# Joining the negative lags of two pairs in a long convolution, and moving small work around it

## The diff under test

In 14 of 16 groups of two pairs (pairs 2 to 29) the first pair, which leads, computes only its wide products; its negative lags and narrow products move into the second pair, which follows, where the negative lags of both stand next to each other. A new semaphore counts finished wide products, a third buffer for the float32 x is added, and VectorE takes the sums of the leading pair out during the following one. The kernel rows of a body are made behind the joined negative lags. The tables are made in the first body instead of the second, the bias product goes behind the convolution, five of the twelve idle products at the start are dropped, the stores of the last rows change order, and the second stage is cut into groups of 5, 5, ..., 5, 3 units instead of 4, 5, ..., 5, 4, with two outputs computed ahead in its beginning.

```diff
-            return xc[:, q - 2, :].rearrange("p (h t) -> p h t", h=2) if 2 <= q < HELD else xf[:, q % 2]
+            if 2 <= q < HELD or q % 3 == 2:
+                return xc[:, q - 2 if q < HELD else 2, :].rearrange("p (h t) -> p h t", h=2)
+            return xf[:, q % 3]
...
-        counts = [4] + [FIVE] * ((len(units) - 8) // FIVE) + [4]
+        counts = [FIVE] * (len(units) // FIVE) + [len(units) % FIVE]
...
-                made += own if g == 1 else sorted(own, key=lambda p: p.slot != 2)
+                made += own if g in (0, 1, len(counts) - 1) else sorted(own, key=lambda p: p.slot != 2)
...
-                if h == 0:
-                    move_part(queue, C - 2 + h, g, 1)
+                move_part(queue, C - 2 + h, g, 1)
                 store_part(queue, PAIRS - 1, h, g)
-                if h == 1:
-                    move_part(queue, C - 2 + h, g, 1)
...
+        def leads(i, k):
+
+            return k % 2 == 0 and 2 <= i * PG + k < PAIRS - 2
+
+        def follows(i, k):
+            return k % 2 == 1 and leads(i, k - 1)
...
-                if i < 2:
-                    return int(i == 1 and k == PG - 1)
-                return 2 if k == 2 and i < 7 or k == 1 and i in (4, 5) else 1
+                if i == 0 or i == BODIES - 1 and k == PG - 1:
+                    return 0
+                return 2 if k == 2 and 2 <= i < BODIES - 1 else 1
...
-                    pool.wait_ge(y_done, i * GROUP + (2 * k + 1))
+                    pool.wait_ge(main_done, i * PG + k + 1)
...
-                need(act, conv_done, 2 * q - 2)
                 if q >= HELD:
+                    act.wait_ge(conv_done, 2 * q - 4)
                     copy_x(q)
+                    act.wait_ge(main_done, q - 1)
                     nc.scalar.copy(xh[:, q % 2], ps_t[:]).then_inc(xh_done, 1)
                     return
+                need(act, main_done, q - 1)
                 act.wait_ge(xf_done, q + 1)
...
-                need(act, conv_done, i * GROUP + (k // 2 * 2 - 2))
+                need(act, main_done, i * PG + k // 2 - 1)
...
-                    if pair_exists(i, k + 3) and i + k > 0:
+                    if pair_exists(i, k + 3) and i + k > 0 and not follows(i, k):
...
                             split_x(i, k + 1)
                         split_w(i, 2 * (k + 1))
+                        split_w(i, 2 * (k + 1) + 1)
                         if k % 2 == 0 and makes(i) and i + k > 0:
                             waves(i * 2 + (k // 2 + AHEAD))
-                        split_w(i, 2 * (k + 1) + 1)
                         if i + k == 0:
                             waves(AHEAD)
...
-                    if k == 2 and decays_left(i):
+                    if pair_exists(i, k + 3) and follows(i, k):
+                        load_x(i, k + 3)
+                    if k == PG - 1 and decays_left(i):
...
-            act.wait_ge(tables_done, 1)
-            nc.scalar.activation(gelu_first[:], cols[:, 0, 0:1], ACT.Gelu)
+            nc.scalar.activation(gelu_first[:], phase[:, 0:1], ACT.Gelu)
...
-                        if i + k < 2:
+                        if i + k < 2 or k % 2 == 0:
...
-                    if pair_exists(i, k + 1) and i + k > 1:
+                    if follows(i, k):
+                        keep_pair(i, k - 1)
+                    if pair_exists(i, k + 1) and i + k > 1 and k % 2 == 1:
                         split_w(i, 2 * (k + 1) + 1)
-                    keep_pair(i, k)
-                    if i == 1 and k == 0:
+                    if not leads(i, k):
+                        keep_pair(i, k)
+                    if i == 0 and k == 2:
                         tables()
-                    if i == 1 and k == 2:
-                        dve.wait_ge(bias_mm, 1)
-                        nc.vector.tensor_copy(cols[:, :, 0:2], ps_k[:, 1, 0:B].rearrange("p (q b) -> p q b", b=2)
-                                              ).then_inc(tables_done, 1)
 
             bodies_of(body1)
+            dve.wait_ge(bias_mm, 1)
+            nc.vector.tensor_copy(cols[:, :, 0:2], ps_k[:, 1, 0:B].rearrange("p (q b) -> p q b", b=2)
+                                  ).then_inc(bias_done, 1)
...
-            idle_products(8)
+            idle_products(5)
             kernels(1)
             pe.wait_ge(xf_done, 1)
             transpose_x(0, HELD - 1)
-            idle_products(4)
...
+            idle_products(2)
...
+            def negative(i, k, h):
+                first = slice(0, B) if h == 0 else slice((CH - 1) * B, CH * B)
+                nc.tensor.matmul(
+                    ps_y[(1 - h) * B:(2 - h) * B, 2 * (k % 2) + h, :].rearrange("p (m t) -> p m t", t=P),
+                    xf_of(i * PG + k)[:, h, first], lags(wf, 2 * k + h, -1, DUOS), start=False, stop=False)
+
+            def narrow(i, k, h):
+
+                for c in range(SPLIT, CH - 1):
+                    last = duo_product(i, k, h, c)
+                last.then_inc(conv_done, 1)
...
+                if leads(i, k):
+                    for h in range(2):
+                        pe.wait_ge(wl_done, i * GROUP + (2 * k + h + 1))
+                        for c in range(SPLIT):
+                            last = duo_product(i, k, h, c)
+                    last.then_inc(main_done, 1)
+                    return
+                if follows(i, k):
+                    for h in range(2):
+                        pe.wait_ge(wl_done, i * GROUP + (2 * k + h + 1))
+                        duo_product(i, k, h, 0)
+                    for n in (k - 1, k):
+                        for h in range(2):
+                            negative(i, n, h)
+                    if makes(i):
+                        kernels(i * 2 + (k // 2 + AHEAD))
+                    for h in range(2):
+                        narrow(i, k - 1, h)
+                    for h in range(2):
+                        for c in range(1, SPLIT):
+                            last = duo_product(i, k, h, c)
+                        if h == 1:
+                            last.then_inc(main_done, 1)
+                        narrow(i, k, h)
                     return
                 pe.wait_ge(wl_done, i * GROUP + (2 * k + 1))
                 for c in range(SPLIT):
-                    duo_product(0, c)
+                    duo_product(i, k, 0, c)
                 if i == 0 and k == 1:
                     kernels(AHEAD)
                 pe.wait_ge(wl_done, i * GROUP + (2 * k + 2))
-                duo_product(1, 0)
+                duo_product(i, k, 1, 0)
                 for h in range(2):
-                    negative(h)
-                for c in range(SPLIT, CH - 1):
-                    last = duo_product(0, c)
-                last.then_inc(conv_done, 1)
-                for c in range(1, CH - 1):
-                    last = duo_product(1, c)
-                last.then_inc(conv_done, 1)
+                    negative(i, k, h)
+                narrow(i, k, 0)
+                for c in range(1, SPLIT):
+                    last = duo_product(i, k, 1, c)
+                last.then_inc(main_done, 1)
+                narrow(i, k, 1)
...
                         transpose_x(i, k + 1)
-                    if k % 2 == 1 and makes(i) and i + k > 1:
-                        kernels(i * 2 + (k // 2 + AHEAD))
                     conv(i, k)
-                    if i == 1 and k == 1:
-                        pe.wait_ge(onehot_done, 1)
-                        pe.wait_ge(in_late, 48)
-                        nc.tensor.matmul(ps_k[:, 1, 0:B], bs[:], onehot[:], start=True, stop=True).then_inc(bias_mm, 1)
 
             bodies_of(body1)
+            pe.wait_ge(onehot_done, 1)
+            pe.wait_ge(in_late, 48)
+            nc.tensor.matmul(ps_k[:, 1, 0:B], bs[:], onehot[:], start=True, stop=True).then_inc(bias_mm, 1)
...
-            for n in groups[0]:
+            for n in groups[0] + groups[1][:1]:
                 hidden(n)
+            for n in groups[0][:2]:
+                outputs(n)
+            for n in groups[1][1:]:
+                hidden(n)
+            outputs(groups[0][2])
             for g, group in enumerate(groups):
+                if g == 0:
+                    continue
```

More of the change, by code:

```diff
@@ L252, in build_program @@
         bias_mm = sem("bias_mm")
+        bias_done = sem("bias_done")
         limit_done = sem("limit_done")
@@ L268, in build_program @@
         conv_done = sem("conv_done")
+        main_done = sem("main_done")
         y_done = sem("y_done")
@@ L425, in body1 @@
                         load_w(i, k + 2)
+                    if follows(i, k) and makes(i):
+                        store_kernels(i * 2 + (k // 2 + AHEAD))
                     if not (isinstance(i, int) and (i == 0 and k == 0 or i == BODIES - 1 and k == PG - 1)):
                         store_y(i - (k == 0), (k - 1) % PG)
-                    if k % 2 == 1 and makes(i):
+                    if k % 2 == 1 and makes(i) and not follows(i, k):
                         store_kernels(i * 2 + (k // 2 + AHEAD))
@@ L433, in body1 @@
```

(67 more changed lines are left out.)

## What the kernel has to compute

```python
def _L0_cond_ref(u, log_dt, C, log_A_real, A_imag, D, length):
    K = _get_kernel(log_dt, C, log_A_real, A_imag, Lq)   # 2 * Re(sum_n Ct[h,n] * exp(dtA[h,n] * l))
    kf = jnp.fft.rfft(K, n=2 * Lq)
    uf = jnp.fft.rfft(u, n=2 * Lq)
    y = jnp.fft.irfft(uf * kf[None], n=2 * Lq)[..., :Lq]
    y = y + u * D[:, None]
    return y * (jnp.arange(Lq)[None, :] < length[:, None])[:, None, :]

def _L1_cond_ref(x, session_ids, channel_counts, seq_lens, W_sess, b_sess, W2, b2):
    xm = x * cmask[:, :, None]
    h = jnp.einsum('bct,bch->bht', xm, W_sess[session_ids]) + b_sess[session_ids][:, :, None]
    h = jax.nn.gelu(h, approximate=False)
    out = jnp.einsum('bht,hs->bst', h, W2) + b2[None, :, None]
    return out * tmask[:, None, :]

x = x + _L0_cond_ref(x, ...)      # first stage
x = x + _L1_cond_ref(x, ...)      # second stage
```

## Where the time went without the edit

| What | Value |
|---|---|
| Time, median of 3 runs | 409.29 us (408.92 to 409.98) |
| Profiled execution, its own time | 408.63 us |
| Span of the profile | 406.9 us |
| TensorE busy | 387.5 us (95%) |
| VectorE busy | 282.1 us (69%) |
| ScalarE busy | 242.7 us (60%) |
| GpSimd busy | 240.6 us (59%) |
| Share of TensorE in the chain that ended last | 89% |
| Mean rate of the DMA over the span | 251 GB/s |

### Its profile

The page is one execution under the profiler, slowest core; times in us unless marked ns, Lnnn a source line. Parts: engine busy times, 40 slices in busy tenths (PEclk is TensorE's granted clock), DMA queues, the critical chain, the costliest instruction groups (busy, mean ns, idle before and its releaser), DMA issues.

```text
span 406.9 us, 6960 instructions
## 1 busy us (share of the span) xinstructions
PE 387.5 (95%) x2304; PEld 268.4 (66%) x2304; DVE 282.1 (69%) x529; ACT 242.7 (60%) x353; POOL 240.6 (59%) x208
## 2 busy tenths in 40 slices
PE   2799999999999999999999999998999999999994
PEld 1678787878888887888788878874343343433441
DVE  6889779788888989988989887450344443344434
ACT  5965653854755657637556543533677667776671
POOL 6301001035487778787888878863566677666776
PEclk9999999999999999999999999999999999999998
DMA  5589999889789789899797897935979898999725
GB/s 113 161 250 311 293 272 288 275 201 351 214 241 323 222 258 307 233 287 277 230 322 223 239 331 225 237 74 166 327 214 308 259 309 263 291 297 279 260 103 208
DMA packets 94433, 102.15 MB, mean 251 GB/s; under 512 B 9158, under 2 KB 78286, under 8 KB 94398
## 3 DMA queue, kind: packets, MB, share of 16 engines
q1 hardware_dynamic: 61838, 85.55, 68.4%
q10 hardware_dynamic: 32560, 16.16, 14.8%
HBM read 67.77 MB, written 33.85 MB: 250 GB/s over the span
## 4 chain that ended last, share of the span: by engine, by line
PE 89%; ACTq 3%; ACT 3%; issue 1%; POOL 1%; DVE 1%; DMA 1%; POOLq 0%; DVEq 0%
PE ps_y L1007 36%; PE ps_y L1089 11%; PE ps_t L1099 10%; PE ps_y L1004 8%; PE ps_y L1013 8%; PE ps_t L943 6%; PE ps_k L1089 4%; PE ps_k L1099 3%; ACTq L300 1%; POOL xin L561 1%; ACTq L572 1%; PE ps_y L943 1%; PE ps_k L950 1%; PE ps_k L974 1%; DMA xc<-xin 1%
## 5 line engine op out<-in xcount | busy, mean ns | idle before, releaser
L1007 PE MATMUL ps_y<-wh,xh 128*128 128x384 f32 (+2 forms) x320 | 109.5, 342 | 0.0
L1007 PE MATMUL ps_y<-wl,xh 128*128 128x384 f32 (+2 forms) x320 | 104.3, 326 | 0.0
L1007 PE MATMUL ps_y<-wh,xl 128*128 128x384 f32 (+2 forms) x320 | 104.1, 325 | 0.0
L530 POOL TENSOR_SCALAR tmask<-row_t,cols 128x1024 uint8<-128x1024 f16 x32 | 102.1, 3190 | 3.1
L599 ACT COPY xf<-ps_t 128x1024 f32<-128x1024 f32 x28 | 28.5, 1018 | 94.4 <-PE ps_t L943 94.4
L537 POOL TENSOR_TENSOR wb<-ws,cols 64x128 f32<-64x128 f32 x64 | 40.3, 630 | 63.5 <-DVE xin L861 35.8
L857 DVE TENSOR_TENSOR wl<-wf,wh 128x896 fp32r<-128x896 f32 x62 | 70.7, 1147 | 2.8 <-ACT wh L630 2.4
L681 ACT ACTIVATE wf<-ps_y,cols 128x512 f32<-128x512 f32 (+1 forms) x104 | 62.6, 684 | 14.1 <-PE ps_y L1089 13.6
L1007 PEld LDWEIGHTS ps_y<-wh,xl 128*128 128x128 f32 x320 | 60.1, 188 | 2.7
L1007 PEld LDWEIGHTS ps_y<-wl,xh 128*128 128x128 f32 x320 | 60.4, 189 | 1.4
L1007 PEld LDWEIGHTS ps_y<-wh,xh 128*128 128x128 f32 x320 | 60.3, 188 | 1.5
(11 more groups left out here) (153 smaller groups left out, 464.1 us busy)
## 6 DMA issues: line engine op xcount, KB each, us to landing
wf<-kr SPq DMA_DIRECT2D x31, 1024.0 KB, 7.2
xcd<-xin SPq DMA_DIRECT2D x126, 128.0 KB, 5.7
out<-xin SPq DMA_DIRECT2D x31, 512.0 KB, 5.2
xin<-in_x ACTq DMA_DIRECT2D x116, 128.0 KB, 5.7
wl<-xcd SPq DMA_DIRECT2D x16, 512.0 KB, 4.8
xc<-xcd SPq DMA_DIRECT2D x14, 512.0 KB, 4.4
xin<-in_x SPq DMA_DIRECT2D x12, 128.0 KB, 3.1
wf<-kr SPq DMA_DIRECT2D x4, 256.0 KB, 4.4
```

The costliest lines, as they stand in the source:

```text
L530: nc.gpsimd.tensor_scalar(tmask[:, q, :], row_t[:], cols[:, q, 3:4], None, ALU.is_lt).then_inc(tmask_done, 1)
L1007: last = nc.tensor.matmul(dst, v[:, xs, h, cols], lags(w, (2 * k + h) % 4, c, duos), start=(c == 0 and t == 0), stop=False)
```

## Timing with the edit

Faster: a run takes 1.4% less time than it did.

The kernel takes 403.6 us (median of four runs, 403.35 to 403.81) against 409.27 us before in the same comparison. The ratio is 0.9858, with a 95% interval from 0.9846 to 0.987: about 5.8 us are gained (5.7 us by the two medians). The span of the profiled execution falls from 406.9 to 401.4 us.

The account below looks back on a forecast made before the run. TensorE was taken to bound the first stage. Gains of 4.9 (joining), 0.6 (start), about 1 and 0.3 us (second stage) sum to 6.8 us, giving 402.5 us; small new waits make it 403.1 us, range 401.3 to 406.5 us.

Parts of the forecast that it names:

- The joining: First stage: grouping two pairs' half-width negative lags pays one entry and exit (0.35 us) instead of two, 14 times: 4.9 us gained.
- Idle products: At the start: dropping five of twelve idle products gains 0.6 us, limited by low weights that VectorE finishes at 21.28 us.
- the bound of 1.3 us: At the start: the most that dropping five idle products could give, by the 2.33 us of the first eight.
- The second stage: Second stage regrouped: about 1 us gained at its start, where TensorE waits for Gelus, and 0.3 us at its end.
- a fuller beginning: Start of the second stage: two outputs brought forward and the third slot filled should fill about 1 us of TensorE's waiting.
- a shorter last group: End of the second stage: a shorter last group leaves GpSimd less behind, 0.3 us gained.
- The other side: Convolution: VectorE late in the shorter leading pair, 14 following pairs wait 0.7 us each, 9.8 us added, 412.5 us; called unlikely.
- the half microsecond estimated: Leading pair of two: VectorE's slack, some 0.5 us, estimated by adding up the usual lengths of its operations.
- small waits: Whole kernel: small new waits make 403.1 us likelier than the summed 402.5 us.

## Review

### Why the prediction was right, and where it was not

The main cause of the measured 5.8 us is the joining of the negative lags of two pairs, which shortened the convolution by 5.3 us. TensorE loses time when it changes between products of full output width (128 columns of the array) and of half (64): the first half-width passes cost 0.15 us more than those in a run, and the full-width passes behind them 0.20 us more. Joining two pairs does this once instead of twice, 14 times. Putting only full-width passes between the two pairs' negative lags, with the same number of products in the same precision, took most of the gain away again: the kernel took 408.41 us, 0.29% below the kernel before instead of 1.42% below, which is 4.6 us (3.7 to 5.5 us by the two intervals). The steps of 15.97 and 15.61 us in the two traces give 14 x 0.36 = 5.0 us. The Trainium skill, "TensorEngine Tiling (Array Packing)", section "Tiling Modes", says that changing the tiling mode drains TensorE. The trace agrees in so far as time is lost at each such change; it shows the price here, 0.35 us for going to half width and back, and not what the engine does in that time.

**The joining, predicted 4.9 us.** Right in mechanism and nearly in size: the step of two pairs fell from 15.99 to 15.61 us, 0.38 us instead of the predicted 0.35 us, 5.3 us in all. Without the joining, and with all the rest of the change, the kernel took 410.3 us, 0.18% more than before.

**What the prediction did not count in the convolution: about 1.0 us.** Before, one step in the second body took 17.0 us because TensorE computed the bias product there and waited for VectorE's factors for the kernel rows. The bias product went behind the convolution, and the joined order has the kernel rows' product behind the negative lags, 2.2 us after its factors are ready. With the pairs apart that wait came back in some steps (16.31 us in one of them), which is why undoing the joining cost more than the 5.3 us of the widths: the convolution became 6.9 us longer. By the rows before, about half of the 1.0 us is the bias product (0.51 us) and half the wait (0.52 us); neither was run by itself.

**Idle products, predicted 0.6 us.** Five of twelve products at the start that compute nothing were dropped. The first convolution product came 0.41 us earlier and then waited 0.60 us for the low weights. The limit was named rightly, but the weights were not done earlier, and the product starts 0.14 us after them. (Five of the eight idle products that took 2.33 us would be 1.46 us, not the bound of 1.3 us that the prediction gave; the low weights were the tighter bound.) This was read from the two traces and not run alone.

**The second stage, predicted to gain 1.3 us: this step failed.** The prediction had about 1 us from a fuller beginning and 0.3 us from a shorter last group. The stage lost: from the first hidden product to the last output TensorE needed 122.7 us instead of 120.9 us. The prediction looked at the beginning of the stage and at GpSimd's adds at the end, and missed that the last group now has its wide piece first. TensorE's narrow output of the group before it shares a PSUM bank with the last group's narrow hidden piece and waited 1.76 us for that piece's Gelu. With only the order of these two pieces exchanged the kernel took 401.63 us, 2.0 us less, and TensorE needed 120.86 us for the same stretch.

That is hardly less than the 120.94 us before, so the fuller beginning did not bring its 1 us either. Before, TensorE had done the hidden products of 14 units and the outputs of 9 in the first 12.66 us; after, those of 15 and 10 in 13.21 us. One unit more of both is worth 0.93 us (a group of five units repeats every 4.65 us), so about 0.4 us was gained there (an estimate from these rows), and the new end of the stage took about 0.3 us of it back. With the old grouping put back the kernel took 402.57 us, 0.9 us more than with the two pieces exchanged, but there TensorE also waited 0.68 us for rows to be loaded, which it did not in the kernel before. The predicted 0.3 us behind the last output came: 5.98 us became 5.68 us.

**The other side, a wait in each of 14 following pairs.** The leading pair is shorter than a pair was before, and the prediction feared that VectorE would not finish the next weights in it: 0.7 us of waiting 14 times, 9.8 us. (Added to its sum of 402.5 us that is 412.3 us, not the 412.5 us that it gave.) The wait did not come. In one leading pair of the profile after, VectorE finished the second low weight at 136.41 us and TensorE needed it at 137.19 us; over the 14 pairs this slack is 0.57 to 0.97 us, near the half microsecond estimated, and TensorE was busy without a break in the convolution from 53 to 245 us. What happens when VectorE has more to do there was not tried.

The main term was right by its mechanism, but that the sum was so near (403.6 us measured, 403.1 us predicted) was luck, because errors cancelled. In the spans the convolution gave 1.4 us more than the 4.9 us forecast and the passage between the stages 0.3 us that was not counted; the start gave 0.2 us less, and the second stage, with the end behind it, 2.8 us less than hoped (1.5 us lost instead of 1.3 us gained). Together that is 5.5 us instead of 6.8 us; 0.6 us of the difference had been set aside for small waits.

### What to carry to other kernels

Where an engine is busy all the time, look for passes that are longer than the same pass elsewhere in the same trace: four narrow passes at 0.64 us against 0.44 us pointed to the cost, and a reordering without one product less removed half of it. Group products by the part of the array that they use, and price the grouping by a run of the same products that already exists in the trace. When groups are recut, follow every buffer that two groups share through the last group as well: the order of two pieces there decided about 2 us. And before a part that is put back is read as the price of that part, see whether the rest of the change gives it a wait that it did not have.

### What the runs showed of the hardware that was not expected

The same price is paid in the second stage. The chain of the kernel after, one group of five units (hidden products L1131 of 64 rows by 128 columns, outputs L1141 of 128 rows by 64 columns), and before it the outputs of an earlier group, where a narrow piece stands inside a run of outputs:

```profile
284.89 0.43 PE ps_k L1141 x4
285.33 0.86 PE ps_t L1141 x4
...
290.90 0.63 PE ps_k L1131 x4
291.54 1.72 PE ps_y L1131 x8
293.25 0.58 PE ps_k L1141 x4
293.84 1.72 PE ps_t L1141 x8
```

A narrow output piece inside a run takes 0.43 us, half of the 0.86 us of a wide one; a wide hidden piece takes 0.86 us too (two in 1.72 us), so 0.43 us is taken for a narrow one there as well. The first piece behind each change takes 0.63 and 0.58 us, so each group pays 0.35 us again, about 9 us for 26 groups (an estimate from these rows; no run joined two groups).

The DMA engines were busy for longer with the same bytes: the queue that carries most of the x loads rose from 14.8% to 19.4% of the engines' span with 16.16 MB in both, and from 53 to 245 us the share of the DMA engines rose from 0.91 to 1.02 while the rate went only from 267 to 274 GB/s. No wait of TensorE came of it in the convolution, and the median x load landed sooner after its issue, 4.5 us instead of 5.7 us. Why it rose was not tried.
